# Layer norm, gated MLPs and a Taylor term on eight cores: float tiles ahead of most integer tiles, projections first, fuse weights loaded early

## What was changed

The 24 tiles become units in the order AABBBBBBBBBAAAAAAAAAAAAB. The local projections are the first matmuls, and their weights the first loaded after x; they come in two halves, and GpSimd, not ScalarE, makes their high parts. The first two units come in three transfers each. The fuse weights are loaded after unit 5, and GpSimd works on them after its conversion of the second integer tile, before that of the third. The seven Taylor terms follow units 2, 4, ... 14. In the last groups of matmuls the Taylor passes stand before those of the last hidden tile, and only the latter wait for it. Row statistics are reordered, and GpSimd normalizes the first 128 rows. Down weights of integer tiles get buffers of their own (4), and float high and low parts four each; the two idle matmuls before the first tile go.

```diff
+ORDER = "AABBBBBBBBBAAAAAAAAAAAAB"
+UNITS = len(ORDER)
+NTH = [ORDER[:u].count(ORDER[u]) for u in range(UNITS)]
+UNIT_A = [u for u in range(UNITS) if ORDER[u] == "A"]
+UNIT_B = [u for u in range(UNITS) if ORDER[u] == "B"]
...
-HI = 5
-LO = 4
+INTS = 4
 WARM = 20
-KEEP_WARM = 2
-EARLY = 2
-LOCAL = 2
+SPLIT = 2
+FUSE_AFTER = 5
+FUSE_FROM = 1
...
-            sp.dma_start(fraw[:, :, :].rearrange("p m h -> p (m h)"), wfuse).then_inc(s_fuse, 16)
+            for n in range(2):
+                part = slice((1 - n) * CW, (2 - n) * CW)
+                sp.dma_start(lraw[:, part], wlocal[:, part]).then_inc(s_local[n], 16)
+            for u in range(SPLIT):
+                for p, part in enumerate(PARTS):
+                    sp.dma_start(target(u)[:, part], source(u)[:, part]).then_inc(s_part[u][p], 16)
+                    if u == 0 and p == 1:
+                        sp.dma_start(vecs[:, :], vec).then_inc(s_vec, 16)
...
+                if u == FUSE_AFTER:
+                    sp.dma_start(fraw[:, :, :].rearrange("p m h -> p (m h)"), wfuse).then_inc(s_fuse, 16)
+            sp.dma_start(dsb[:, :], dscale).then_inc(s_ds, 16)
...
+            pool.wait_ge(s_neg, 1)
+            pool.wait_ge(s_rs, 1)
+            pool.tensor_scalar(xn[:, 0, :], xrow[:, 0, :], negm[:, 0:1], rstd[:, 0:1], ALU.add, ALU.mult)\
+                .then_inc(s_xn[0], 1)
+            for n in range(2):
+                part = slice((1 - n) * CW, (2 - n) * CW)
+                pool.wait_ge(s_local[n], 16)
+                pool.tensor_scalar(lhi[:, part], lraw[:, part], 1.0, 1.0, ALU.mult, ALU.mult).then_inc(s_lhi, 1)
...
+            for a, u in enumerate(UNIT_A):
+                ints = raw[:, u % RAW, :].bitcast(I32)
...
+                for p, part in enumerate((GATE, UP)):
+                    pool.wait_ge(*landed(u, p))
+                    pool.tensor_scalar(wint[:, a % INTS, part], ints[:, part], 1.0, 1.0, ALU.mult, ALU.mult).then_inc(s_int, 1)
+                if a == FUSE_FROM:
...
+                    for m in range(G + 1):
+                        fuse(m)
...
             act.wait_ge(s_eps, 1)
             act.activation(unused[:, 0:1], eps[:, :], ACT.Sqrt)
             for i in range(RT):
                 act.wait_ge(s_ag, i + 1)
                 act.activation(rstd[:, i:i + 1], mv[:, i, 1:2], ACT.Sqrt, bias=eps[:, 0:1]).then_inc(s_sd, 1)
+                if i == 0:
+                    act.activation(negm[:, :], mv[:, 0, 0:1], ACT.Copy, scale=-1.0).then_inc(s_neg, 1)
+            for i in range(RT):
+                act.wait_ge(s_T, i + 1)
+                act.activation(xhi[:, :, i * P:(i + 1) * P], turned(i), ACT.Copy).then_inc(s_xhi, 1)
+            for i in range(RT):
+                act.wait_ge(s_xlo, i + 1)
+                act.activation(xhi16[:, :, i * P:(i + 1) * P], turned(i), ACT.Copy, scale=XS).then_inc(s_xhi16, 1)
             act.activation(unused[:, 1:2], eps[:, :], ACT.Silu)
...
+            integers_down(0)
...
+                if u + 2 < UNITS and ORDER[u + 2] == "B":
+                    weights_high(u + 2)
+            for i in range(RT):
+                act.wait_ge(s_ascaled, i + 1)
+                act.activation(g[:, i, :], g[:, i, :], ACT.Silu).then_inc(s_g, 1)
...
+            stats(0)
+            aggregate(0)
+            stats(1)
+            inverse(0)
+            aggregate(1)
+            inverse(1)
+            dve.wait_ge(s_rs, 2)
+            dve.tensor_scalar(xn[:, 1, :], xrow[:, 1, :], mv[:, 1, 0:1], rstd[:, 1:2], ALU.subtract, ALU.mult)\
+                .then_inc(s_xn[1], 1)
+            local_low(0)
+            for i in range(RT):
+                rows = slice(i * P, (i + 1) * P)
+                dve.wait_ge(s_xhi, i + 1)
+                dve.tensor_tensor(xlo[:, :, rows], turned(i), xhi[:, :, rows].bitcast(F32), ALU.subtract).then_inc(s_xlo, 1)
+            local_low(1)
...
+            local_out()
...
-                if LOCAL <= t <= LOCAL + G:
-                    term(t - LOCAL)
...
+                if u + 2 < UNITS and ORDER[u + 2] == "B":
+                    weights_low(u + 2)
+                if u >= 2 and u % 2 == 0 and u // 2 - 1 <= G:
+                    term(u // 2 - 1)
+
+            dve.wait_ge(s_ds, 16)
+            dve.wait_ge(s_down, UNIT_A[-1] + 1)
+            for i in range(RT):
+                dve.tensor_tensor(g[:, i, :], acc_a[i][:, :], dsb[:, :], ALU.mult).then_inc(s_ascaled, 1)
...
+            def local():
+                distance, projection = banks(-1)
+                far, near_by = slice(CW, 2 * CW), slice(0, CW)
+                pe.wait_ge(s_xhi, RT)
+                pe.wait_ge(s_lhi, 1)
+                times(distance, lhi[:, far], xhi, first=True)
+                pe.wait_ge(s_lhi, 2)
+                times(projection, lhi[:, near_by], xhi, first=True)
+                pe.wait_ge(s_llo, 1)
+                times(distance, llo[:, far], xhi)
+                pe.wait_ge(s_xlo, RT)
+                times(distance, lhi[:, far], xlo, final=True).then_inc(s_gate, 1)
+                times(projection, lhi[:, near_by], xlo)
+                pe.wait_ge(s_llo, 2)
+                times(projection, llo[:, near_by], xhi, final=True).then_inc(s_up, 1)
...
+                    if u == 0:
+                        pe.wait_ge(s_xhi16, RT)
+                        times(gate, w[:, GATE], xhi16, first=True)
+                        pe.wait_ge(s_int, 2)
+                        times(up_bank, w[:, UP], xhi16, first=True)
+                        pe.wait_ge(s_xlo16, RT)
+                    else:
...
-            def last_down_and_taylor(bank, i, cols, start):
-
-                rows, t = slice(i * P, (i + 1) * P), TILES - 1
-                passes = [(h[:, t % HB, rows], w[:, cols]) for h, w in down_passes(t)]
+            def taylor_and_last_down(bank, i, cols, start):
+                rows, u = slice(i * P, (i + 1) * P), UNITS - 1
                 for m in range(G + 1):
-                    passes += [(a[:, m, rows], w[:, m, cols]) for a, w in ((thi, fhi), (tlo, fhi), (thi, flo))]
-                for p, (a, w) in enumerate(passes):
-                    ins = pe.matmul(bank, a, w, start=(start and p == 0), stop=(p == len(passes) - 1))
+                    for p, (a, w) in enumerate(((thi, fhi), (tlo, fhi), (thi, flo))):
+                        pe.matmul(bank, a[:, m, rows], w[:, m, cols], start=(start and m == 0 and p == 0), stop=False)
+                pe.wait_ge(s_hlo, UNITS)
+                passes = down_passes(u)
+                for p, (h, w) in enumerate(passes):
+                    ins = pe.matmul(bank, h[:, u % HB, rows], w[:, cols], start=False, stop=(p == len(passes) - 1))
                 ins.then_inc(s_s, 1)
...
-            first_gate_up()
-            for t in range(1, TILES):
-                if t == LOCAL:
-                    local()
-                gate_up(t)
-                if t >= 2:
-                    down(t - 2)
-            down(TILES - 2)
-            pe.wait_ge(s_hlo, TILES)
+            local()
+            for u in range(UNITS):
+                gate_up(u)
+                if u >= 2:
+                    down(u - 2)
+            down(UNITS - 2)
```

More of the change, by code:

```diff
@@ L35 @@
 JB = (FB + P - 1) // P
-TILES = JA + JB
 CW = KT * P
 CHUNK = 3 * CW
-GATE, UP, DOWN = (slice(i * CW, (i + 1) * CW) for i in range(3))
+GATE, UP, DOWN = PARTS = tuple(slice(i * CW, (i + 1) * CW) for i in range(3))
+ORDER = "AABBBBBBBBBAAAAAAAAAAAAB"
[3 more added lines that the diff above has]
+UNIT_B = [u for u in range(UNITS) if ORDER[u] == "B"]
+assert len(UNIT_A) == JA and len(UNIT_B) == JB
 RAW = 6
-HI = 5
-LO = 4
+INTS = 4
+WD = 4
+WB = 4
 HB = 3
 WARM = 20
-KEEP_WARM = 2
-EARLY = 2
-LOCAL = 2
+SPLIT = 2
+FUSE_AFTER = 5
+FUSE_FROM = 1
 XS = 2.0 ** 11
@@ L78, in build @@
         mv = sb("mv", [P, RT, 2], F32)
+        negm = sb("negm", [P, 1], F32)
         rstd = sb("rstd", [P, RT], F32)
@@ L86, in build @@
         raw = sb("raw", [P, RAW, CHUNK], F32)
-        wint = sb("wint", [P, HI, 2 * CW], F16)
-        whi = sb("whi", [P, HI, CHUNK], F32R)
-        wlo = sb("wlo", [P, LO, CHUNK], F32R)
+        wint = sb("wint", [P, INTS, 2 * CW], F16)
+        wdown = sb("wdown", [P, WD, CW], F32R)
+        whi = sb("whi", [P, WB, CHUNK], F32R)
+        wlo = sb("wlo", [P, WB, CHUNK], F32R)
         lraw = sb("lraw", [P, 2 * CW], F32)
@@ L125, in build @@
         s_ds = sem("s_ds")
-        s_local = sem("s_local")
+        s_local = [sem(f"s_local{i}") for i in range(2)]
         s_fuse = sem("s_fuse")
-        s_first = [sem(f"s_first{i}") for i in range(2)]
+        s_part = [[sem(f"s_part{u}_{p}") for p in range(3)] for u in range(SPLIT)]
         s_raw = [sem(f"s_raw{i}") for i in range(RAW)]
@@ L141, in build @@
         s_sd = sem("s_sd")
+        s_neg = sem("s_neg")
         s_rs = sem("s_rs")
-        s_xn = sem("s_xn")
+        s_xn = [sem(f"s_xn{i}") for i in range(RT)]
         s_T = sem("s_T")
@@ L153, in build @@
         s_int = sem("s_int")
-        s_int_early = sem("s_int_early")
```

(275 more changed lines are left out.)

53 lines of the change are left out of this document (2 added, 51 removed).

## The computation

```
xn = layernorm(x)                                # x: 2048 x 512
# s: Taylor part and float MLP (F = 1248, S = 128, G = 6)
approx_up = xn @ up_w.T
delta = xn @ gate_w.T - local_point
approx = approx_up @ local_approx_output.T
for m in 1..6:                                   # delta^m * exp(-discount[m-1]), m > 4 only where |delta| <= 2.5
    approx += (delta**m * exp(-discount[m-1]) * approx_up) @ fuse_weight[:, :, m-1].T
s = approx + (silu(xn @ ffn_gate_w.T) * (xn @ ffn_up_w.T)) @ ffn_down_w.T
# g: MLP with weights of -1, 0, 1 as int32 and float scales (FF = 1792)
g = silu((silu(xn @ (gate_t * gate_s).T) * (xn @ (up_t * up_s).T)) @ (down_t * down_s).T)
out = x + s * g
```

## Baseline

| what | before |
|---|---|
| median time (3 runs: 116.93 to 117.46) | 117.31 us |
| span of the profiled execution, slowest of 8 cores | 117.4 us |
| spans of the 8 cores | 113.8 to 117.4 us |
| TensorE (PE) busy | 104.9 us, 89% |
| VectorE (DVE) busy | 68.2 us, 58% |
| ScalarE (ACT) busy | 49.2 us, 42% |
| GpSimd (POOL) busy | 43.6 us, 37% |
| bytes moved | 22.69 MB, mean 193 GB/s |

### Its profile

How to read it: one execution, slowest core, us unless ns; L and a number is a source line. 1 busy time by engine, 2 the same in 40 slices (tenths; PEclk the granted TensorE clock), 3 DMA queues, 4 the chain that set the end, 5 groups by cost and what they waited for, 6 DMA issues and landing times.

```text
span 117.4 us, 1939 instructions; the slowest of 8 cores (113.8 to 117.4 us)
## 1 busy us (share of the span) xinstructions
PE 104.9 (89%) x716; PEld 90.7 (77%) x716; DVE 68.2 (58%) x130; ACT 49.2 (42%) x104; POOL 43.6 (37%) x60
## 2 busy tenths in 40 slices
PE   6856799999999999999999999999999930999990
PEld 4546579888888877889999999999999810778980
DVE  0754273768888864378886675598988430000552
ACT  5283343445544446577775376364271420000000
POOL 2005625446744448100000000099999999000000
PEclk9997559999999999999999999999999998559997
DMA  2999999999999999999999899000000000000211
GB/s 91 209 251 315 317 314 318 338 335 312 329 337 310 331 323 325 324 333 339 329 312 276 214 276 347 34 0 0 6 0 0 0 0 0 0 0 0 86 54 45
DMA packets 4905, 22.69 MB, mean 193 GB/s; under 512 B 672, under 2 KB 928, under 8 KB 4768
## 3 DMA queue, kind: packets, MB, share of 16 engines
q1 hardware_dynamic: 4896, 22.56, 60.5%
HBM read 22.04 MB, written 0.52 MB: 192 GB/s over the span
## 4 chain that ended last, share of the span: by engine, by line
PE 52%; DMA 20%; POOL 19%; DVE 2%; SPq 2%; issue 2%; POOLq 1%; ACT 1%; DVEq 0%
PE gate L442 13%; PE up L442 13%; DMA fraw<-in_wfuse 11%; PE acc_a L479 11%; PE acc_b L496 10%; DMA raw<-in_wA 8%; POOL flo L261 7%; POOL fraw L256 7%; POOL fhi L259 4%; PE gate L496 2%; DVE wlo L331 2%; PE gate L534 1%; PE up L534 1%; POOLq L59 1%; SPq L200 1%
## 5 line engine op out<-in xcount | busy, mean ns | idle before, releaser
L241 POOL TENSOR_SCALAR wint<-raw 128x512 f16<-128x512 int32 x28 | 17.8, 653 | 25.0 <-DMA raw<-in_wA 21.0
L331 DVE TENSOR_TENSOR wlo<-raw,whi 128x512 fp32r<-128x512 f32 x30 | 22.7, 811 | 1.4 <-ACT whi L276 1.1
L305 ACT ACTIVATE hhi<-h 128x256 fp32r<-128x256 f32 x24 | 10.0, 417 | 31.2 <-DVE h L392 29.9
L398 DVE TENSOR_TENSOR hlo<-h,hhi 128x256 fp32r<-128x256 f32 x24 | 13.2, 550 | 11.2 <-ACT hhi L305 11.2
L276 ACT ACTIVATE whi<-raw 128x512 fp32r<-128x512 f32 x30 | 16.6, 616 | 0.0
L479 PE MATMUL acc_a<-whi,hhi 128*128 128x512 f32 x28 | 12.0, 430 | 0.0
L256 POOL TENSOR_SCALAR fraw<-fraw 128x512 f32<-128x512 f32 x1 | 0.6, 618 | 28.8 <-DMA fraw<-in_wfuse 28.8
L479 PE MATMUL acc_a<-whi,hlo 128*128 128x512 f32 x28 | 11.0, 392 | 0.0
L415 DVE TENSOR_TENSOR xn<-acc_b,lraw 128x256 f32<-128x256 f32 (+1 forms) x3 | 1.5, 511 | 15.0 <-PE acc_b L496 15.0
L261 POOL TENSOR_TENSOR flo<-fraw,fhi 128x512 fp32r<-128x512 f32 x7 | 9.7, 1383 | 0.6
L392 DVE SCALAR_TENSOR_TENSOR h<-up,vecs,sg 128x256 f32<-128x256 f32 x14 | 6.7, 480 | 4.8 <-PE up L442 3.3
(11 more groups left out here) (112 smaller groups left out, 223.0 us busy)
## 6 DMA issues: line engine op xcount, KB each, us to landing
raw<-in_wA SPq DMA_DIRECT2D x13, 768.0 KB, 12.2
raw<-in_wB SPq DMA_DIRECT2D x10, 768.0 KB, 8.8
fraw<-in_wfuse SPq DMA_DIRECT2D x1, 1792.0 KB, 13.3
xrow<-in_x SPq DMA_DIRECT2D x2, 256.0 KB, 3.0
raw<-in_wA SPq DMA_DIRECT2D x1, 512.0 KB, 6.8
lraw<-in_wlocal SPq DMA_DIRECT2D x1, 512.0 KB, 10.6
raw<-in_wA SPq DMA_DIRECT2D x1, 256.0 KB, 7.9
dsb<-in_dscale SPq DMA_DIRECT2D x1, 256.0 KB, 8.6
```

The costliest lines, as they stand in the source:

```text
L241: pool.tensor_scalar(wint[:, t % HI, part], ints[:, part], 1.0, 1.0, ALU.mult, ALU.mult).then_inc(s_int, 1)
L305: act.activation(hhi[:, t % HB, :], h32[:, t % 2, :], ACT.Copy).then_inc(s_hhi, 1)
L331: dve.tensor_tensor(wlo[:, b % LO, part], raw[:, t % RAW, part], whi[:, t % HI, part].bitcast(F32), ALU.subtract).then_inc(s_wlo, 1)
L398: dve.tensor_tensor(hlo[:, t % HB, :], h32[:, t % 2, :], hhi[:, t % HB, :].bitcast(F32), ALU.subtract)\
```

## On the chip

Change in run time: +2.7%.

The changed kernel took 119.34 us (median; 119.18 to 119.59) beside 117.38 us for the kernel before on the same chip: a ratio of 1.0268, 95% interval 1.0218 to 1.0318. It is slower.

A forecast was written before the change was run, and what follows sets the result against it. The prediction took TensorE to bound the kernel away from its two ends, with the loss at the end. It summed 117.3 - 8.0 (end) - 0.5 (head) + 0.7 (VectorE) = 109.5 us, range 106.5 to 113.0.

The forecast's parts named there:

- The 5.0 us wait and the 3.0 us of low clock at the end go: Last matmuls: TensorE's wait for GpSimd's last low fuse weights and the slow matmuls after it vanish, 8.0 us gained.
- The head gains 0.5 us: Kernel start: same matmuls in another order; the clock, granted at 0.55 between 10 and 15 us, may improve, 0.5 us gained.
- VectorE gives back 0.7 us, since the low parts are made two units ahead: Float units: Taylor terms join VectorE's work while GpSimd makes fuse weights; 0.7 us lost in all.
- The strongest way to the other side: Nine float units: VectorE limits at some 0.8 us each, TensorE's clock falls in waits, near 118 us; slower had chance 0.04.
- a term was priced at 1.2 us: Float units: VectorE's estimated time per Taylor term, every second unit, from 2.1 us for five operations in the integer stretch.

## Review

### Why the prediction was wrong

The main cause of the slower time: VectorE could not serve the float units while GpSimd made the fuse weights and the Taylor terms were to be made too. Beside that work of GpSimd's one low part of a weight took VectorE 1147 ns in place of 687. The stretch of nine float units took 46.9 us on the profiled execution's slowest core (median of the eight cores 43.9). With the fuse work mostly left out, and the terms where the change puts them, it took 36.9 us. That is 10 us lost on the slowest core (7 by the median): 6.7 us of TensorE's waits for low parts of weights, 2.9 us of matmuls at the lower clock after them, and 0.5 us that no single row shows.

- *The 5.0 us wait and the 3.0 us of low clock at the end go.* Right. The last groups of matmuls took 11.4 us in place of 14.4 and nothing waited ahead of them. On the other cores of the kernel before, wait and low clock together came to 5.3 to 7.8 us.
- *The head gains 0.5 us.* Right in sign: the third unit's work began at 18.3 us in place of 19.9 on the slowest cores, and at 18.3 in place of 18.5 by the median of the eight.
- *VectorE gives back 0.7 us, since the low parts are made two units ahead.* This is the step that failed: 10 us were given back on the slowest core. Three readings went wrong in it, and are told below.
- *The strongest way to the other side* named just this: VectorE as the limit of the float units, with waits in which the clock falls, ending near 118 us. A slower kernel was given 4 in 100.

First, the row of 80 to 90 us of the kernel before, VectorE busy 9.03 of 10, was read as a stretch with room. VectorE's timeline there (start us, us, line, operation):

```profile
80.35 0.41 DVE L392 SCALAR_TENSOR_TENSOR h<-up,sg 128x256 f32<-128x256 f32 x1
81.25 0.63 DVE L398 TENSOR_TENSOR hlo<-h,hhi 128x256 fp32r<-128x256 f32 x1 [0.49 <-ACT hhi L305]
81.84 3.37 DVE L331 TENSOR_TENSOR wlo<-raw,whi 128x512 fp32r<-128x512 f32 x3
85.13 0.41 DVE L392 SCALAR_TENSOR_TENSOR h<-up,sg 128x256 f32<-128x256 f32 x1
```

It had no room: VectorE runs in order, and the missing 1 us is its wait for ScalarE's high part (hhi) between two operations of each tile. Float tiles there came every 4.8 to 5.0 us on VectorE, against TensorE's 4.2. TensorE was busy throughout because it was using up the lead of the low parts: the first one of a tile was done 3.2 us before TensorE needed it ahead of the fuse work (73.31 against 76.52 us), and 1.2 us three tiles later (87.95 against 89.16). The float tiles ended there.

Second, a term was priced at 1.2 us from integer units, where GpSimd worked under half of the time. Beside a GpSimd that hardly stops (4.8 of 5 us) the same three operations took 2.9 us.

Third, a lead is a stock that is used up once, and it is time that counts, not units. In the changed kernel the float units began with a wait for low parts, and the lead was 1.4 us when GpSimd started on the fuse weights (28.60 against 30.04 us). With 5.2 us for a unit without a term and 7.7 us with one, against 4.2, VectorE fell behind by about 2.2 us a unit on average, and the lead was gone within two units.

The runs set the two loads apart. With the fuse work thinned and the terms kept, the kernel took 0.9486 times the kernel before; with the terms moved behind the float units and the fuse work kept, 0.9765; with both in place, 1.0268. Counted from the first, GpSimd's work beside the float units cost about 2.8% of the time of the kernel before without the terms and 7.8% with them. Terms without GpSimd's work cost the float units nothing (36.9 us on six of eight cores, TensorE's own pace). The larger part of the loss thus comes neither from the early fuse work alone nor from the terms alone, but from both in one stretch. And the early fuse work was sound where no terms stood beside it: in the kernel before, loading the fuse weights ahead of the sixth float tile, with the terms in the integer stretch, brought the time to 0.9589. That is less than the whole change with its terms moved out (0.9765).

Not settled: how much of the 2.8% is the low parts' slowness and how much the heads of single executions: within one execution of the changed kernel and of its two variants the first float matmul began 1.8 to 3.8 us apart between cores.

### What to carry to other kernels

Read the room of an in-order engine by the spacing of its repeated work (here 4.8 us a tile against 4.2), and not by its busy share, in which waits for other engines look like room. Read a lead in microseconds, at the place where it will be used. Before work is moved into an idle engine's gap, price the neighbours with that engine running without a stop: rows for it were there in the kernel before, in the stretch where both worked (three low parts in 3.4 us, where 1.9 is usual). Moving two pieces of work into one stretch can cost more than the two moves singly.

### What the runs showed of the hardware

VectorE's operations on two inputs in SBUF slowed down beside GpSimd's fuse operations, by 0.4 to 0.7 us each on average, and GpSimd's own work kept going meanwhile (busy 4.7 to 4.9 of each 5 us). In the changed kernel low parts of weights took 687 ns before GpSimd began and 1147 ns beside it, low parts of hidden tiles 425 and 982 ns. The hidden tile, with one input in PSUM, stayed at 410 to 420 ns. The operation that rounds a term (thi), with a single tensor input, in SBUF, went from 287 to 974 ns, so two inputs are not the only case; no run here shows why. GpSimd's kind of operation matters. In the run in which most of the fuse work was left out, GpSimd wrote zeros for 6 us, and beside that VectorE's low parts ran at their usual speed (timeline of GpSimd, then of VectorE):

```profile
18.41 3.10 POOL L260 MEMSET flo<- 128x3584 f32 x1
```

```profile
18.54 1.90 DVE L349 TENSOR_TENSOR wlo<-raw,whi 128x512 fp32r<-128x512 f32 x3 [0.61 <-ACT whi L282]
```

1.90 us for three is what they took with GpSimd idle (1.90 at 24.00 us in the changed kernel), where beside the fuse operations three took 2.7 to 3.8 us (32.28 to 44.65 us). The Trainium skill, "SBUF — State Buffer", section "Who interferes with whom", states that a VectorE instruction with two SBUF inputs contends with a GpSimd instruction that reads SBUF, and not with one that only writes it. The traces agree on both halves, by the numbers above.
